# Two-layer adapter kernel: expert numbers read per batch, eight delta buffers, a fourth adapter among the expert slots, raw weights loaded between page loads

## The edit

The diff does this:

- `experts_of` reads the four expert numbers of a batch after the transposes of the next batch and ahead of the merge or centroids of this one; before, each was read behind the wait for its accumulator.
- The ring of delta buffers has 8 places (was 6).
- Four adapters' centroids come before the joint and four in it, at batches 1, 4, 7 and 10; the twelve merges move to batches 2, 3, 5, 6, 8, 9 and 11 to 16.
- Raw weights (1 MB each) of adapter 4 load behind the first centroids; those of adapters 5, 6 and 7 are issued behind the pages of batches 1, 3 and 5. The first two weight blocks for merges are issued ahead of the joint instead of behind the pages of batch 1.
- Some semaphores are shared that were separate.

```diff
--- before.py
+++ after.py
@@ -59,15 +59,15 @@
 SB = 4
 SLOTS = 80
 NBATCH = SLOTS // SB
-DL = 6
+DL = 8
 PTS = 6
 NMERGE = LB * IDS
 ORDER = (4, 5, 6, 7, 0, 1, 2, 3)
-MERGE_BATCH = [2, 3, 5, 6] + list(range(8, 16))
+MERGE_BATCH = [2, 3, 5, 6, 8, 9] + list(range(11, 17))
 NM2 = len(MERGE_BATCH)
-MC_FIRST = 5
-MC_BATCH = {1: 5, 4: 6, 7: 7}
-RAW_SEM = (0, 1, 2, 3, 0, 2, 3, 2)
+MC_FIRST = 4
+MC_BATCH = {1: 4, 4: 5, 7: 6, 10: 7}
+RAW_AFTER = {1: 5, 3: 6, 5: 7}
 LATE = 3 * PAIRS - 3
 MERGE_TILE = [-1] * 3 + [3 * p for p in range(PAIRS - 1) for _ in range(1 + (p == 5))] + [LATE] * 2 + [NT] * 2
 MERGE_TURN = [None] * NM2 + MERGE_TILE
@@ -283,7 +283,7 @@
         alloc(raws, "two_rows_here", [P, 2 * L])
         cent_raw = wide[0:C, :]
         raws.close()
-        raw = [w_id[:, :, :], raw_a[:, :, :], raw_b[:, :, :], raw_late[:, :, :], w_id[:, :, :], raw_a[:, :, :]]
+        raw = [w_id[:, :, :], raw_a[:, :, :], raw_b[:, :, :], raw_late[:, :, :], mw_f32[0][:, 6, :, :], raw_a[:, :, :]]
         raw += [mw_f32[1][:, e, :, :] for e in (6, 7)]
 
         fold = ExitStack()
@@ -399,14 +399,13 @@
         pr_lo = sem("prepared_lo")
         tb_ev = sem("slot_table_ready")
         tb_ps = sem("slot_rows_in_psum")
-        tb_rdy = sem("slot_rows_ready")
+        tb_rdy = sem("slot_rows_and_zero_rows_ready")
         s_pt = [sem(f"records_loaded_{n}") for n in range(PTS)]
         f_rdy = sem("fill_rows_ready")
         s_fill = sem("records_filled")
         tp_ps = sem("gatedT_in_psum")
         gh_rdy = sem("gatedT_hi")
         gl_rdy = sem("gatedT_lo")
-        gl_zero = sem("gatedT_lo_lower_rows_zero")
         e_ps = sem("expert_in_psum")
         d_ev = sem("delta_ready")
         s_add = [sem(f"delta_added_{n}") for n in range(DL)]
@@ -426,7 +425,6 @@
         mc_ps = sem("merged_c_in_psum")
         mc_hi = sem("merged_c_hi")
         mc_ev = sem("merged_c_ready")
-        s_l1l = sem("ffn_bias_loaded")
         s_l1c = sem("layer1_consts")
         s_xr = [sem(f"base_rows_loaded_{n}") for n in range(XR)]
         s_dr = [sem(f"deltas_loaded_{n}") for n in range(DR)]
@@ -602,17 +600,11 @@
             sp.dma_start(raw[0], cw[0, :, :, :]).then_inc(s_raw[0], 16)
             def load_raw(e):
 
-                sp.dma_start(raw[e], cw[e, :, :, :]).then_inc(s_raw[RAW_SEM[e]], 16)
-
-            for e in (4, 5):
-                sp.wait_ge(ct_mm, e - 3)
-                load_raw(e)
-            sp.wait_ge(b_done, H)
-            sp.wait_ge(ct_mm, 3)
-            sp.wait_ge(x1_st[2], 16 * len(range(2, NG, XB)))
-            load_raw(6)
-            sp.wait_ge(g_rdy, NG)
-            load_raw(7)
+                sp.dma_start(raw[e], cw[e, :, :, :]).then_inc(s_sk[e - GH], 16)
+
+            sp.wait_ge(ct_mm, 1)
+            load_raw(4)
+            sp.wait_ge(ct_mm, 2)
 
             def load_block(m):
 
@@ -622,6 +614,8 @@
                 sp.dma_start(w_blk[m % 2], cw[e, :, :, P * k:P * k + P]
                              ).then_inc(s_raw[m % 2], 16)
 
+            for m in range(2):
+                load_block(m)
             sp.wait_ge(tb_rdy, 2)
             sp.wait_ge(s_fill, 16 + 16 * len(FILLS))
             for n in range(2):
@@ -632,10 +626,10 @@
                         sp.wait_ge(s_add[s % DL], 16 * (s // DL + 1))
                 for j in range(SB - 1):
                     load_page(sp, SB * b + j)
-                if b == 1:
-                    sp.wait_ge(ct_mm, MC_FIRST)
-                    for m in range(2):
-                        load_block(m)
+                if b in RAW_AFTER:
+                    if b == 1:
+                        sp.wait_ge(x1_st[2], 16 * len(range(2, NG, XB)))
+                    load_raw(RAW_AFTER[b])
                 for m in range(2, NM2 + 2):
                     if block_batch(m) == b:
                         load_block(m)
@@ -691,7 +685,7 @@
             for n in range(RB):
                 load_rows(n, n)
             sp.wait_ge(m_ps, LB * IDS)
-            sp.dma_start(b1_bc[:, :], bass.AP(ffn_bias.tensor, 0, [[0, P], [1, L]])).then_inc(s_l1l, 16)
+            sp.dma_start(b1_bc[:, :], bass.AP(ffn_bias.tensor, 0, [[0, P], [1, L]])).then_inc(s_db, 16)
             with sp.Fori(1, NT // RB) as c:
                 for n in range(RB):
                     sp.wait_ge(o_rdy, RB * c + n + 1)
@@ -1018,7 +1012,7 @@
 
             def split_high(m):
 
-                act.wait_ge(s_raw[m % 2], 16 * (m // 2 + 1 + RAW_SEM.count(m % 2)))
+                act.wait_ge(s_raw[m % 2], 16 * (m // 2 + 2))
                 if m >= 2:
                     act.wait_ge(m_ps, m - 1)
                 a.activation(w_sp[m % 2][0][:, :, :], w_blk[m % 2], ACT.Copy).then_inc(cw_hi, 1)
@@ -1533,7 +1527,7 @@
                                 ).then_inc(m_lo, 1)
 
             for n in range(2):
-                v.memset(gl[n][R:P, :].bitcast(F32), 0.0).then_inc(gl_zero, 1)
+                v.memset(gl[n][R:P, :].bitcast(F32), 0.0).then_inc(tb_rdy, 1)
             gated_low(0)
             for n in range(XB):
                 dve.wait_ge(x1_st[n], 16 * len(range(n, NG, XB)))
@@ -1643,7 +1637,7 @@
             dve.wait_ge(rs_ps, 1)
             v.tensor_copy(rowsel[:, :], bb[1][:, :]).then_inc(cs_rdy, 1)
             dve.wait_ge(cs_rdy, 4)
-            dve.wait_ge(s_l1l, 16)
+            dve.wait_ge(s_db, 96)
 
             def select(t, n):
 
@@ -1813,7 +1807,10 @@
 
             def centroids(e, waits=0):
 
-                pe.wait_ge(s_raw[RAW_SEM[e]], 16 * (1 + RAW_SEM[:e].count(RAW_SEM[e])))
+                if e < GH:
+                    pe.wait_ge(s_raw[e], 16)
+                else:
+                    pe.wait_ge(s_sk[e - GH], 16 * NG + 16)
                 if e:
                     pe.wait_ge(ct_ev, e)
                 else:
@@ -1875,17 +1872,20 @@
                     last = nc.tensor.transpose(wb[b % 2][0:R, P * j:P * j + P], pt[b % PTS][:, j, 0:R], ident[:, :])
                 last.then_inc(tp_ps, 1)
 
-            def experts(b):
+            def experts_of(b):
+
+                return [pe.value_load(exp_row[0:1, s:s + 1], min_val=0, max_val=E - 1)
+                        for s in range(SB * b, SB * b + SB)]
+
+            def experts(b, numbers):
 
                 pe.wait_ge(gl_rdy, b + 1)
                 if b == 0:
-                    pe.wait_ge(gl_zero, 2)
+                    pe.wait_ge(tb_rdy, 4)
                     pe.wait_ge(x1_rdy, H)
-                for j in range(SB):
-                    col = SB * b + j
+                for j, e in enumerate(numbers):
                     if b:
                         pe.wait_ge(d_ev, SB * b + j - SB + 1)
-                    e = pe.value_load(exp_row[0:1, col:col + 1], min_val=0, max_val=E - 1)
                     mm(acc[j], gh[b % 2][:, P * j:P * j + P],
                        bw[:, bass.ds(e, 1), :].rearrange("p e f -> p (e f)"), start=True, stop=False)
                     mm(acc[j], gl[b % 2][:, P * j:P * j + P],
@@ -1897,11 +1897,12 @@
             for b in range(NBATCH):
                 if b + 1 < NBATCH:
                     transpose_gated(b + 1)
+                numbers = experts_of(b)
                 if b in MERGE_BATCH:
                     merge(MERGE_BATCH.index(b), mc_before(b))
                 if b in MC_BATCH:
                     centroids(MC_BATCH[b], merges_before(b))
-                experts(b)
+                experts(b, numbers)
                 if b in MC_BATCH:
                     centroids_back(MC_BATCH[b])
```

## The computation

```python
# layer 0: u = masked SSM convolution of x (128 x 32 rows of 512)
base_out = einsum('bsi,oi->bso', u, base_w) + base_b
res_hidden = einsum('bsi,ri->bsr', u, A)                      # R = 64
probs = softmax(einsum('bsi,ei->bse', u, router_w))           # E = 16 experts
topw, topi = top_k(probs, 2); topw /= sum(topw) + 1e-6
combine = sum(one_hot(topi, 16) * topw[..., None], axis=-2)
x = x + base_out + 0.5 * einsum('bse,bsr,eor->bso', combine, res_hidden, B)
# layer 1: per batch row an adapter (one of 8) of 512 x 512, then a gated dense layer
y = einsum('bsi,boi->bso', x, weight[adapter_ids])
dots = softmax(y @ centroids.T / 0.1); hits = dots > 0.01
query_sel = any(hits, axis=1); row_sel = any(hits, axis=0)[assignments]
x = x + where(query_sel[:, None] & row_sel[None, :], y @ ffn_weight.T + bias, 0)
```

## Where the time went without the edit

| | |
|---|---|
| median of 3 runs | 721.34 us (720.45 to 722.0) |
| profiled execution | 719.26 us, span 717.5 us |
| busy, share of the span | PE 84%, DVE 62%, POOL 59%, ACT 26% |
| HBM traffic | 200 GB/s over the span |
| mean granted clock | 0.921 |

### Its profile

How to read it: one execution, slowest core, us unless ns; L and a number is a source line. 1 busy time by engine, 2 the same in 40 slices (tenths; PEclk the granted TensorE clock), 3 DMA queues, 4 the chain that set the end, 5 groups by cost and what they waited for, 6 DMA issues and landing times.

```text
span 717.5 us, 11881 instructions
## 1 busy us (share of the span) xinstructions
PE 599.2 (84%) x3368; PEld 500.9 (70%) x3369; DVE 442.0 (62%) x908; ACT 187.0 (26%) x348; POOL 424.6 (59%) x454
## 2 busy tenths in 40 slices
PE   0349999999999886999986468788787989999993
PEld 0239999999999633666762357677666868888882
DVE  6976567666776743666776044656645556666663
ACT  3103333333222112333441032223313211212110
POOL 5602235755675760666777637885784027777876
PEclk9959999999999997999999778879868899999997
DMA  6656557649785165676886749996995124444431
GB/s 182 160 125 223 140 153 216 196 128 271 232 260 157 37 208 175 206 229 228 268 250 262 272 148 350 360 344 237 350 347 180 45 88 151 159 149 143 156 127 38
DMA packets 93270, 142.61 MB, mean 199 GB/s; under 512 B 29224, under 2 KB 45966, under 8 KB 92194
## 3 DMA queue, kind: packets, MB, share of 16 engines
q1 hardware_dynamic: 77346, 100.59, 47.1%
q0 software_dynamic: 12992, 40.71, 14.7%
q10 hardware_dynamic: 2880, 0.67, 0.5%
HBM read 90.84 MB, written 52.93 MB: 200 GB/s over the span
## 4 chain that ended last, share of the span: by engine, by line
PE 58%; DVE 14%; POOL 9%; issue 8%; DMA 7%; ACT 2%; SPq 2%; POOLq 0%; DVEq 0%
PE acc L1778 15%; PE work L1732 9%; PE acc L1865 7%; PE acc L1980 5%; POOL out_tile L903 4%; PE bcast L1865 4%; PE work L1911 3%; PE bcast L1936 3%; PE acc L1889 2%; PE bcast L1980 2%; PE acc L1891 2%; DVE x1T_lo L1558 2%; PE work L1718 2%; DVE cond_w_lo L1521 2%; PE bcast L1824 1%
## 5 line engine op out<-in xcount | busy, mean ns | idle before, releaser
L806 POOL TENSOR_TENSOR yT_lo<-y_masked,yT_hi 128x512 fp32r<-128x512 f32 x32 | 41.7, 1302 | 88.2 <-ACT yT_hi L961 88.2
L1080 ACT ACTIVATE x1T_hi<-work 128x512 fp32r<-128x512 f32 x78 | 46.5, 598 | 157.7 <-PE work L1911 157.7
L841 POOL DMA_INDIRECT gated_by_expert<-records,record_places x64 | 64.4, 1006 | 19.7 <-issue 16.5
L1732 PE MATMUL work<-uT_hi,hankel 128*128 128x512 f32 (+3 forms) x256 | 66.0, 331 | 2.3 <-DMA hankel<-k_rev 2.0
L1558 DVE TENSOR_TENSOR x1T_lo<-work,x1T_hi 128x512 fp32r<-128x512 f32 x78 | 52.5, 684 | 17.9 <-ACT x1T_hi L1080 17.7
L1516 DVE TENSOR_TENSOR x_group<-acc,base_b_bc 128x512 f32<-128x512 f32 x80 | 51.3, 682 | 5.0 <-DMA expert_deltas_sorted<-x_group,ntroids_then_assignments 3.4
L874 POOL DMA_INDIRECT expert_deltas_sorted<-x_group,records_of_slots x32 | 31.5, 984 | 34.2 <-DVE x_group L1516 27.8
L1732 PEld LDWEIGHTS work<-uT_hi,hankel 128*128 128x128 f32 x256 | 46.8, 193 | 5.7 <-DVE uT_lo L1330 2.3
L1865 PE MATMUL acc<-ffn_wT_hi,cond_w_hi 128*128 128x512 f32 x80 | 33.2, 553 | 19.1 <-DVE cond_w_lo L1521 15.5
L906 POOL DMA_INDIRECT out_dram<-out_tile,out_row_of_tile x39 | 39.5, 1014 | 15.8 <-POOL out_row_of_tile L895 10.7
L1936 PE MATMUL bcast<-merged_c,x1T_hi 128*128 x156 | 26.8, 297 | 25.4 <-DVE x1T_lo L1558 25.1
(11 more groups left out here) (338 smaller groups left out, 1508.9 us busy)
## 6 DMA issues: line engine op xcount, KB each, us to landing
hankel<-k_rev SPq DMA_DIRECT2D x32, 512.0 KB, 6.7
merged_w_lo_place<-expert_deltas_sorted SPq DMA_DIRECT2D x19, 512.0 KB, 5.5
x_group<-in_x_dram SPq DMA_DIRECT2D x32, 256.0 KB, 4.9
cond_w<-in_L_cond_weight_dram SPq DMA_DIRECT2D x32, 256.0 KB, 3.9
x_rows<-x_base_sorted SPq DMA_DIRECT2D x27, 256.0 KB, 4.2
x_by_tile<-x_rows SPq DMA_DIRECT2D x27, 256.0 KB, 4.5
cond_w<-x_by_tile SPq DMA_DIRECT2D x27, 256.0 KB, 2.7
two_rows<-expert_deltas_sorted SPq DMA_DIRECT2D x10, 512.0 KB, 5.1
```

The costliest lines, as they stand in the source:

```text
L841: g.indirect_dma_start(rec_dram, bass.IndirectOffsetOnAxis(ap=place_u[gr % 2][:, m:m + 1], axis=0), both[:, m, :], None, bounds_check=last ...
L1080: a.activation(xts[n][0][:, :, :], wb[n][:, :], ACT.Copy).then_inc(hi, 1)
L1732: last = mm(wb[1][:, P * d:L], sk[i][:, a, cols], uT[h % 2][b][:, 0:LB - d, :].rearrange("p k b -> p (k b)"), start=(d == 0 and a == 0 and ...
```

## Timing with the edit

Change in run time: +0.93%.

The changed kernel takes 726.06 us (median of 24 runs), the kernel before 720.00 us (median of 24). The ratio is 1.0093, 95% interval 1.0073 to 1.0114: slower by some 6 to 7 us. Every ratio here is formed from the undisturbed executions of the two kernels, taken in several rounds, while the medians are over all executions, so a ratio is not quite the quotient of the two medians beside it. The profiled execution of the changed kernel took 723.36 us.

What follows compares the result with a forecast made beforehand. GpSimd's indirect stores were taken to set the pace of the 80 slots between 282 and 400 us. Terms -3 - 1.4 + 2 + 1.5 gave about -1 us: 720.5 us predicted, range 715.5 to 727.

Steps and rivals of the forecast that it cites:

- the reads were counted as 0: Reading experts' numbers early saves PE gaps of about half a microsecond that GpSimd's pace hides anyway: 0 us.
- GpSimd's pace: Between 282 and 400 us, each indirect store takes 0.98 plus 0.30 us; 80 need 103 us whatever PE does.
- The strongest way to the other side: Third 1 MB load delays blocks 6 us, four reads idle PE before merges; PE paces early batches: 727 us (slower: 0.36).
- The gain at the start: Two 1 MB loads issued at 261.7 us no longer run beside the fill records the first pages await: -3 us.
- The fourth adapter: Among the slots: 3.58 us of PE and a 2.4 us starvation, partly given back by fewer merges before: +2 us.
- The blocks behind a 1 MB load: 1 MB loads precede the blocks issued at 295.1 us in SyncE's queue; DVE waits between two deltas: +1.5 us.
- The eight buffers: Eight delta buffers should hide GpSimd's single 1.4 us starvation from a late weight block: -1.4 us.

## Review

### Why the time went up where a small gain was forecast

**The main cause is the reading of the experts' numbers a batch at a time.** PE stands idle behind four register reads in a row, in the joint (the stretch in which 80 slots go through PE, DVE and GpSimd, in batches of four). From GpSimd's first store to its last the joint took 111.8 us before and 122.5 in the changed kernel. Two kernels were run that differ in this alone; in both, the two weight blocks are issued ahead of the third 1 MB raw weight instead of behind it (called blocks first below), and the rest is the changed kernel. They took 719.63 us (ratio to the kernel before 0.9977, interval 0.9942 to 1.0013) with a number read per slot and 724.84 us (1.0085, interval 1.0051 to 1.0118) with four read after the transposes; the stores spanned 116.0 and 122.5 us. Put into the kernel before and nothing else changed, the early reads cost 0.94% (interval 0.58 to 1.30), the whole change 0.93%.

**The step that failed: the reads were counted as 0.** The prediction said that they save gaps of half a microsecond which GpSimd's pace hides anyway. Such gaps were there: in the kernel before PE waited 0.2 to 0.8 us ahead of an expert eleven times, 4.5 us in all, but only from 351 us on. What the 0 left out is the idle time that the reads themselves make ahead of merges and centroids, in the batches before. A read is not free: on PE's sequencer the load takes 0.41 us in the median (0.29 to 1.03) and the register operations after it 0.15 us, and four in a row took 2.8 us at the first batch (277.6 to 280.4 us) and 3.0 us at batch 6 (316.8 to 319.8). The price of one stood in the trace of the kernel before as well (0.35 and 0.15 us at the median). There each read ran while earlier work, often the twelve matmuls of a merge that take 2.8 us, was still going through PE, and the experts followed at one per 0.46 us without a gap. Put ahead of the merge, the four reads run beside the experts of the last batch (1.8 us) and the transposes of 0.44 us only. What is left over is PE's idle time: 2.04 us at the first batch, where nothing was queued, and 0.6 to 1.2 us ahead of a merge or of centroids. From the first expert to the merge of batch 6 that is 2.04 + 1.01 + 0.83 + 1.20 + 0.63 = 5.7 us. Not every batch pays: behind an adapter's centroids the merge waits in both kernels, 0.4 to 0.5 us before and 0.4 to 0.7 in the changed one, and ahead of the centroids of batches 7 and 10 no such gap stands. The Trainium skill's page "Advanced Engine Details and Errata", section "Sequencer Loop", says that the sequencer pushes engine instructions into a queue in which they wait for their semaphores; the trace agrees in that the matmuls ahead of the reads ran on without a gap, and shows that those behind a read did not start before it was over.

**GpSimd's pace did not hide it.** The prediction took the 1.28 us per store as the pace of the whole joint. In the kernel before, a batch with a merge costs PE 5.0 us and four stores cost 5.15, so GpSimd falls behind by only 0.1 us per batch, and wherever an adapter's centroids (4.6 us of PE) come, it runs out of slots and stands idle (starves). With the reads ahead, a merge batch takes PE 5.9 us in the changed kernel (318.83 to 324.72) and 6.0 in the kernel before with the early reads alone (302.52 to 308.56), more than the four stores, so GpSimd gathers no stock in it at all. Up to the last batch with centroids, therefore, PE's time is the joint's time, and a gap in PE shows up as a longer starvation later: 4.5 us at batch 4 and 3.4 at batch 7, where the kernel before had 2.4 and 2.4. The strongest way to the other side in the prediction named just this (four reads in a row leave PE idle and PE paces the early batches, 727 us); this half of it was the right case, and was given too little; its other half, blocks held back by the third 1 MB load, cost nothing that can be measured (below).

**The gain at the start was real, and was spent by batch 1.** The forecast took 3 us off because two 1 MB loads no longer run beside the last records that fill up the slots, for which the first pages wait. The last of these records landed 4.2 us sooner (2.73 against 6.94 us), and the first store came 4.0 us sooner. But the first expert, behind 2.0 us of reads, started only 2.2 us sooner (280.67 against 282.88 us), the first centroids had another 1.0 us ahead of them, and the transposes before these took 0.85 us where they had taken 0.44 (granted clock 0.52 at 284 to 286 us, against 1.00 at 286 to 288 in the kernel before), so the centroids of batch 1 started at 286.3 us against 286.8 before. With numbers per slot and the blocks first they started at 284.1 us.

**The fourth adapter was sized about right, and is paid for by that gain.** The prediction gave +2 us to a fourth adapter's centroids inside the joint. GpSimd starved by 2.3 us at batch 10 in the kernel with numbers per slot and the blocks first, whose whole time is nevertheless not above the kernel before (0.9977, interval 0.9942 to 1.0013). With the reads ahead it did cost: putting that adapter back before the joint, and nothing else, took the ratio from 1.0093 to 1.0045 (interval 1.0005 to 1.0085), as much as reading per slot and nothing else did (1.0046, interval 1.0007 to 1.0085). By these two ratios it would weigh as much as the reads; but reading per slot brought out a starvation of 5.3 us behind a late block (below), and without that the whole loss was gone with all four adapters still in the joint. A fourth adapter there also is what lets the joint start early: with five adapters ahead of it, the records' early landing brought the first store to 285.85 us only, with four to 283.64.

**The blocks behind a 1 MB load: the mechanism was right, its weight depends on PE.** The forecast put +1.5 us on merge blocks (256 KB) that queue behind a 1 MB raw weight and hold DVE. DMA issues around the start of the joint, of the kernel before and then of the changed kernel (tiles, queue, count, KB each, median us to landing):

```profile
cond_w<-in_L_cond_weight_dram SPq DMA_DIRECT2D x4, 256.0 KB, 3.0
```

```profile
cond_w<-in_L_cond_weight_dram SPq DMA_DIRECT2D x2, 256.0 KB, 7.1
```

A block took 7.1 us instead of 3.0. In the changed kernel that cost nothing that can be measured (PE came late to the merge as well): moving the blocks ahead took the ratio from 1.0093 to 1.0085, inside both intervals. With numbers per slot the block was 10.1 us on its way, ScalarE waited 8.0 us for it, GpSimd starved by 5.3 us, and moving the blocks ahead took the ratio from 1.0046 to 0.9977 (their intervals overlap by 0.0006; the profile's starvation of 5.3 us that became 0.4 is the stronger evidence). The Trainium skill's page "DMA: Bandwidth & Descriptors", section "Queues, rings and completion order", states that each DMA engine takes the descriptors of one issuing queue in ring order. The landing times here agree: 3.0 us with no 1 MB load ahead, 7.1 and 10.1 us behind one, and 3.3 and 3.8 us again in the two kernels that issue the blocks first.

**The eight buffers** were to hide the starvation of 1.4 us at batch 14. It is 1.0 us in two pieces in the changed kernel, with 1.1 us more at batch 16, and with numbers per slot and the blocks first it is 0.4 us; with numbers per slot and five adapters before the joint nothing is left of it. The buffers were not run alone, so their share is argued and not shown.

Of the 6.7 us by which the last store is late, part comes back: the two profiled executions differ by 4.1 us. Up to the end of the first merge behind the joint 2.2 us are regained (24.1 us after the last store's start in the kernel before, 21.9 in the changed one): DVE's split ahead of that merge took 0.8 us instead of 1.6 and the merge 4.4 instead of 5.4. These are single executions, and why they differ there is not shown.

What stays open is the size of the remainder: the interval of numbers per slot with the blocks first (0.9942 to 1.0013) holds a gain of 0.2% as well as none.

### What to carry to other kernels

A register read is work for the engine's sequencer, here 0.7 us and more for each of four in a row, and it is free only while enough issued work is still running in front of it; put it behind the long matmuls, not ahead of them, and price it from the queue's own rows. An engine sets the pace by its own rate, as GpSimd by its stores, only as long as it has stock: ask, where it starves, which engine fills the stock, because there every gap of that engine counts. When a change is undone in part, look at the profile before believing the ratio, since a second cost can come out from behind the first.

### What the runs showed of the hardware that was not expected

PE's granted clock rose at different times after the start of the joint. The granted clock of 284 to 288 us (stretch, length, PE busy, granted clock, DMA share, GB/s), numbers per slot first, numbers ahead second, both with the blocks first:

```profile
284.00:288.00 4.00, 4.00 (x11) 1.00 0.72 159
```

```profile
284.00:288.00 4.00, 2.98 (x9) 0.50 0.54 156
```

In the changed kernel's own profiled execution it was the full clock from 286 us on:

```profile
286.00:288.00 2.00, 1.69 (x4) 1.00 1.04 400
```

Of the two levels it was the full 2.4 GHz in the first and the half, 1.2 GHz, in the second. In the first kernel PE had gone from the transposes at 278.44 us straight into the experts, in the second it was idle from 279.6 to 281.6 us and again for 1.0 us. The same eight matmuls of centroids took 3.65 us in one and 5.45 in the other, and GpSimd starved by 3.8 and 8.5 us at batch 1. But the changed kernel's own execution had idle times of the same lengths (2.04 and 1.01 us) and its centroids took 3.62 us. So the idle times alone do not decide it; that the late clock came from them is possible and not shown. Where it came, it cost 1.8 us of PE on top of them.
